# Delta phase of a two-layer network: 512-column projections and convolutions, merged key products, norms on ScalarE, new order

### What is the reference?

```python
def step(S, xs):                       # per chunk, state S per head
    u0_, w_, A_, kd_, qd_, gC_ = xs
    u = u0_ - jnp.einsum('bhcd,bhde->bhce', w_, S)
    o = jnp.einsum('bhts,bhse->bhte', A_, u) + jnp.einsum('bhcd,bhde->bhce', qd_, S)
    S = jnp.exp(gC_)[..., None, None] * S + jnp.einsum('bhcd,bhce->bhde', kd_, u)
    return (S, o)
...
G = jnp.cumsum(gc, -1)
diff = G[..., :, None] - G[..., None, :]
M = jnp.where(strict, bc[..., :, None] * jnp.exp(diff) * jnp.einsum('nbhtd,nbhsd->nbhts', kc, kc), 0.0)
A = jnp.where(incl, scale * jnp.exp(diff) * jnp.einsum('nbhtd,nbhsd->nbhts', qc, kc), 0.0)
Tinv = jax.scipy.linalg.solve_triangular(I + M, jnp.broadcast_to(I, M.shape), lower=True)
u0 = jnp.einsum('nbhts,nbhsd->nbhtd', Tinv, bc[..., None] * vc)
w = jnp.einsum('nbhts,nbhsd->nbhtd', Tinv, (bc * jnp.exp(G))[..., None] * kc)
kd = jnp.exp(G[..., -1:] - G)[..., None] * kc
qd = scale * jnp.exp(G)[..., None] * qc
...
qkvz = hidden_states @ W_qkvz          # q, k, v, z of every head
xp = jnp.pad(mixed, ((0, 0), (K_CONV - 1, 0), (0, 0)))          # mixed: q, k, v
mixed = silu(sum((conv_w[:, j] * xp[:, j:j + T, :] for j in range(K_CONV))))
q = _l2norm(q); k = _l2norm(k)         # x * rsqrt(sum(x * x) + eps)
o = _chunk_gated_delta_rule(q, k, v, g, beta)
xg = o * silu(z)
xg = xg * rsqrt(mean(xg * xg, -1) + 1e-06) * norm_weight
return xg.reshape(B, T, -1) @ W_out
```

### What does the change do?

- Projections of q, k and v are made for two chunks at a time, one half of the column groups in each turn, with 512 columns to a matmul instead of 256. They read the resident input and not the copy of one chunk. ScalarE copies each result with one instruction of 512 columns; the convolution's instructions have 512 columns instead of 256 and are half as many; the tanh of its result goes to a tile of its own.
- The products keys x keys and keys x queries of a batch come from one matmul of 256 columns (two of 128 before).
- GpSimd no longer squares q and k, and TensorE no longer sums the squares against a column of ones. TensorE turns q as well as k, and ScalarE squares the turned rows and sums along them. The same is done for the norm of the output, which was a GpSimd square and a VectorE sum.
- The first level of the inverse is no longer made from four 128x128 turns of M and a predicated copy, but from a 32x32-block transpose of the compact M on VectorE.
- The decay to the end of the chunk is applied to the update (ScalarE, four 128-column copies with a scale) and not to the keys (GpSimd); the state update is two matmuls of 256 columns instead of four of 128. The scale of v moves from VectorE to ScalarE (four 128-column copies).
- All bodies have a new order; level 3 of the inverse and the turn of v go from the turn of chunk i to the next one.

```diff
-            def project(i, p, ct):
-                j = ct // 2
-                if ct == 0:
-                    pe.wait_ge(ld_h[p], 16 * (i // 2 + 1))
-                    pe.wait_ge(ld_wqkv, weights_count(i))
-                out = bank[j][:, (ct % 2) * B * P:(ct % 2 + 1) * B * P]
...
+            def project(s0, ct, done):
+                c0 = s0 % CH
+                pe.wait_ge(ld_wqkv, 16 * (s0 // CH + 1))
                 for k in range(KT):
-                    mm = pe.matmul(out, w_qkv[:, k, ct * P:(ct + 1) * P], h_in[p][:, k].rearrange("p b t -> p (b t)"),
+                    mm = pe.matmul(bank[ct % 2][:], w_qkv[:, k, ct * P:(ct + 1) * P], sh.h[:, k, bass.ds(c0 * (B * P), 2 * B * P)],
                                    start=(k == 0), stop=(k == KT - 1))
-                mm.then_inc(pe_proj, 1)
+            def project_a(i, p):
+                need(pe, dve_rhs, i)
+                if isinstance(i, int) and i == 0:
+                    pe.wait_ge(act_ra, 2)
+                project(pair(i, p), 2 * p, pe_pa)
...
+            def keys_tokens(n, pn):
+                pe.wait_ge(dve_sq, n + 1)
+                need(pe, dve_s, n - 1)
+                for a, side in enumerate((kt, qt)):
+                    for b in range(B):
+                        mm = pe.transpose(bank[4][:, (a * B + b) * P:(a * B + b + 1) * P], side(pn, b), ident)
+                mm.then_inc(pe_kt, 1)
+            def keys_keys(n, pn):
+                need(pe, dve_o, n - 1)
+                for b in range(B):
+                    mm = pe.matmul(bank[5][:, b * 256:(b + 1) * 256], kt(pn, b), qkv[pn][:, 0:2, b, :], start=True, stop=True)
+                mm.then_inc(pe_kqk, 1)
...
-                def keys_tokens():
-                    pe.wait_ge(dve_qkv, 2 * i + 1)
-                    if prev2:
-                        pe.wait_ge(dve_s, i - 1)
-                    for b in range(B):
-                        pe.transpose(bank[4][:, b * P:(b + 1) * P], kt(p, b), ident)
-                    pe.wait_ge(pl_sq, i + 1)
-                    for a in range(2):
-                        for b in range(B):
-                            mm = pe.matmul(bank[4][:, 256 + a * B + b:257 + a * B + b], squares[:, a, b, :], ones,
-                                           start=True, stop=True)
-                    mm.then_inc(pe_k, 1)
-                def keys_keys():
-                    if prev2:
-                        pe.wait_ge(dve_o, i - 1)
-                    for b in range(B):
-                        pe.matmul(bank[5][:, b * P:(b + 1) * P], kt(p, b), kt(p, b), start=True, stop=True)
-                    for b in range(B):
-                        mm = pe.matmul(bank[5][:, (B + b) * P:(B + b + 1) * P], kt(p, b), qt(p, b), start=True, stop=True)
-                    mm.then_inc(pe_kkq, 1)
...
-                def turn_m():
-                    pe.wait_ge(dve_m, i + 1)
-                    if prev:
-                        pe.wait_ge(dve_t, TURNS * i)
-                    for m in range(M):
-                        mm = pe.transpose(bank[6][:, cols(m)], m_neg[p][:, m, :], ident)
-                    mm.then_inc(pe_lev_e, 1)
...
+            def state_update(n, pn):
+                pe.wait_ge(act_ue, n + 1)
+                for b in range(B):
+                    mm = pe.matmul(bank[4][:, b * 256:(b + 1) * 256], k_tok[pn][:, b, :],
+                                   u_end[:, b * RATIO:(b + 1) * RATIO, :].rearrange("p r e -> p (r e)"), start=True, stop=True)
+                mm.then_inc(pe_s, 1)
...
-                def state_update():
-                    pe.wait_ge(act_u, i)
-                    pe.wait_ge(pl_kd, i)
-                    if cur:
-                        pe.wait_ge(act_k, i + 1)
-                    for m in range(M):
-                        mm = pe.matmul(bank[4][:, cols(m)], k_dec[q][:, m // RATIO, m % RATIO, :], u[:, m, :],
-                                       start=True, stop=True)
-                    mm.then_inc(pe_s, 1)
...
+            def body(i, p, live):
                 q = 1 - p
+                if live(1):
+                    turn_blocks(2, i - 1)
+                if live(0):
+                    keys_tokens(i, p)
+                if live(1):
+                    level_block(3, i - 1)
+                if live(0):
+                    exponents(i)
+                if live(1):
+                    keys_state(i - 1, q)
+                    grow_block(3, i - 1)
+                if live(0):
+                    keys_keys(i, p)
+                if live(1):
+                    turn_blocks(3, i - 1)
+                    turn_v(i - 1, q)
                     level_block(4, i - 1)
+                    queries_state(i - 1, q)
                     grow_block(4, i - 1)
+                if live(0):
+                    turn_decay(i)
+                    project_z(i, p, 0)
+                if live(1):
+                    turn_blocks(4, i - 1)
+                    level_pair(i - 1, q)
+                if live(0):
+                    project_z(i, p, 1)
+                if live(1):
+                    grow_pair(i - 1)
+                if live(p - 2):
+                    project_a(i, p)
+                if live(1):
+                    turn_level_half(i - 1, q)
+                if live(p - 2):
+                    project_b(i, p)
+                if live(0):
+                    turn_blocks(0, i)
+                if live(1):
+                    grow_half(i - 1)
+                if live(0):
                     level_block(1, i)
+                if live(1):
+                    updates(i - 1)
+                if live(2):
+                    turn_output(i - 2)
+                if live(0):
                     grow_block(1, i)
+                if live(1):
+                    state_update(i - 1, q)
+                if live(0):
+                    turn_blocks(1, i)
+                if live(1):
+                    attend(i - 1, q)
+                if live(0):
                     level_block(2, i)
+                if live(2):
+                    project_output(i - 2, 0)
+                if live(0):
                     grow_block(2, i)
+                if live(2):
+                    project_output(i - 2, 1)
             turns(pe, body)
...
+            def raw_copy(s0, t, projected, count, done):
+                c0 = s0 % CH
+                act.wait_ge(projected, count)
+                act.activation(raw[:, t, :, bass.ds(c0 * P + 3, 2 * P)].rearrange("p b (c t) -> p b c t", c=2),
+                               bank[t % 2][:].rearrange("p (c b t) -> p b c t", c=2, b=B), ACT.Copy).then_inc(done, 1)
+            def conv_tanh(j, count):
+                act.wait_ge(dve_conv, count)
+                act.activation(tanh[j][:].rearrange("p a b t -> p (a b t)"), conv[j][:].rearrange("p a b t -> p (a b t)"),
+                               ACT.Tanh, scale=0.5).then_inc(act_conv, 1)
+            def square_sums(n):
+                need(act, pl_rn, 2 * n - 1)
+                for a, side in enumerate((1, 0)):
+                    for b in range(B):
+                        ins = act.activation(square[:, a, b], bank[4][:, (a * B + b) * P:(a * B + b + 1) * P], ACT.Square,
+                                             accum_out=norms[:, side, b:b + 1])
+                ins.then_inc(act_sq, 1)
+            def value_rows(n, pn):
+                act.wait_ge(pe_v, n + 1)
+                act.wait_ge(pl_sc, 4 * n + 1)
+                need(act, dve_rhs, n)
+                for m in range(M):
+                    ins = act.activation(v_beta[:, m, :], bank[3][:, cols(m)], ACT.Copy, scale=beta_r[pn][:, m // RATIO, m % RATIO:m % RATIO + 1])
+                ins.then_inc(act_vb, 1)
+            def compact_m(n, pn):
+                act.wait_ge(dve_m, n + 1)
+                for b in range(NB):
+                    rows = slice(SB * b, SB * (b + 1))
+                    ins = act.activation(head_cols(m_cmp[rows]), m_neg[pn][rows, :, rows], ACT.Copy)
+                ins.then_inc(act_mc, 1)
+            def expand_first(n):
+                act.wait_ge(dve_r0, n + 1)
+                for b in range(NB):
+                    rows = slice(SB * b, SB * (b + 1))
+                    ins = act.activation(blk_rows[rows, :, rows], head_cols(r_first[rows]), ACT.Copy)
+                ins.then_inc(act_rx, 1)
+            def update_ends(n, pn):
+                act.wait_ge(pe_u, n + 1)
+                act.wait_ge(ld_end[pn], 16 * (n // 2 + 1))
+                for m in range(M):
+                    ins = act.activation(u_end[:, m, :], bank[3][:, cols(m)], ACT.Copy,
+                                         scale=gate_end[pn][:, 0, m // RATIO, m % RATIO:m % RATIO + 1])
+                ins.then_inc(act_ue, 1)
+            def gated_sums(n):
+                act.wait_ge(pl_gt, n + 1)
+                need(act, pl_on, 2 * n - 1)
+                for m in range(M):
```

(189 more changed lines are left out.)

972 lines of the change are left out of this document (362 added, 610 removed).

### What does the profiler show before the change?

The page is one execution under the profiler, slowest core; times in us unless marked ns, Lnnn a source line. Parts: engine busy times, 40 slices in busy tenths (PEclk is TensorE's granted clock), DMA queues, the critical chain, the costliest instruction groups (busy, mean ns, idle before and its releaser), DMA issues. The chain is left out here.

```text
span 5342.5 us, 106807 instructions
## 1 busy us (share of the span) xinstructions
PE 4699.4 (88%) x33390; PEld 2897.7 (54%) x33390; DVE 3979.5 (74%) x9003; ACT 2336.7 (44%) x6484; POOL 1351.1 (25%) x1984
## 2 busy tenths in 40 slices
PE   4888988988888988988888988985679999999799
PEld 3566666666666666666666666664512222222345
DVE  5788888888888888888888888885577776676333
ACT  0444454444444454444444444442125454455221
POOL 0233333333333333333333333332100000000111
PEclk6899999999999999999999999997779999999899
DMA  2000000000000000000000000000010000000000
GB/s 68 16 19 11 18 16 11 18 11 18 18 11 18 15 15 16 11 18 15 15 18 11 18 17 11 18 11 17 15 25 12 13 12 13 13 12 7 36 8 8
DMA packets 122939, 87.08 MB, mean 16 GB/s; under 512 B 49201, under 2 KB 115761, under 8 KB 122434
## 3 DMA queue, kind: packets, MB, share of 16 engines
q1 hardware_dynamic: 122818, 85.54, 5.6%
HBM read 41.82 MB, written 6.03 MB: 9 GB/s over the span
## 5 line engine op out<-in xcount | busy, mean ns | idle before, releaser
L1757 DVE TENSOR_REDUCE half_max<-m_ps 128x1 f32<-128x512 f32 x1024 | 688.9, 688 | 287.6 <-PE m_ps L1594 285.2
L975 DVE SCALAR_TENSOR_TENSOR conv<-raw,taps,conv 128x256 f32<-128x256 f32 x1536 | 757.2, 539 | 0.0
L1690 ACT ACTIVATE probs<-s_ps 128x1024 f32<-128x1024 f32 x512 | 496.6, 1021 | 520.7 <-PE s_ps L1607 518.9
L520 PE MATMUL bank<-h_in,w_qkv 128*128 128x256 f32 x2048 | 581.2, 407 | 11.0 <-DMA h_in<-h_res 11.0
L1625 PE MATMUL pv_ps<-probs,v_unit 128*32 128x512 f32 x2048 | 522.9, 606 | 0.4 <-ACT probs L1690 0.4
L1594 PE MATMUL m_ps<-k_rows,q_rows 96*128 96x512 bf16 x1024 | 409.4, 400 | 41.0 <-DMA k_rows<-ones_row 28.9
L988 DVE COPY_PREDICATED z_neg<-block_masks_sb,bank 128x512 f32<-128x512 int32 x512 | 375.1, 733 | 63.0 <-PE bank L541 62.5
L880 ACT ACTIVATE r_blk<-bank 32x128 f32<-32x128 f32 x1536 | 406.3, 265 | 13.6
L520 PEld LDWEIGHTS bank<-h_in,w_qkv 128*128 128x128 f32 x2048 | 349.6, 190 | 107.1 <-issue 62.3
L1150 POOL TENSOR_TENSOR squares<-qkv 128x512 f32<-128x512 f32 x128 | 138.7, 1084 | 1019.6 <-DVE qkv L980 1019.6
L876 ACT ACTIVATE r_cmp<-bank 128x128 f32<-128x128 f32 x512 | 141.4, 276 | 548.1 <-PE bank L555 548.1
(11 more groups left out here) (264 smaller groups left out, 9611.2 us busy)
## 6 DMA issues: line engine op xcount, KB each, us to landing
h_in<-h_res SPq DMA_DIRECT2D x128, 256.0 KB, 2.5
q_rows<-qk_rows SPq DMA_DIRECT2D x288, 32.0 KB
w_qkv<-in_L_attn_W_qkvz SPq DMA_DIRECT2D x16, 512.0 KB, 4.0
w_z<-in_L_attn_W_qkvz SPq DMA_DIRECT2D x16, 256.0 KB, 2.9
w_out<-in_L_attn_W_out SPq DMA_DIRECT2D x16, 256.0 KB, 3.1
wmod<-in_L_wmod SPq DMA_DIRECT2D x2, 1536.0 KB, 8.1
qk_rows<-qk_parts SPq DMA_DIRECT2D x16, 192.0 KB, 2.2
k_rows<-qk_rows SPq DMA_DIRECT2D x144, 16.0 KB
```

The source lines that it names most:

```text
L520: mm = pe.matmul(out, w_qkv[:, k, ct * P:(ct + 1) * P], h_in[p][:, k].rearrange("p b t -> p (b t)"), start=(k == 0), stop=(k == KT - 1))
L975: dve.scalar_tensor_tensor(dst, src, w, dst, ALU.mult, ALU.add).then_inc(dve_conv, 1)
L1690: act.activation(probs[slot % 2][:, 2 * pair:2 * pair + 2, :].rearrange("p h q -> p (h q)"), s_ps[pair][:], ACT.Exp, scale=float(HD) ** -0 ...
L1757: dve.tensor_reduce(half_max[:, n // 32, n // 2 % 16, n % 2:n % 2 + 1], m_ps[n % 2][:], AX.X, ALU.max).then_inc(red, 1)
```

### How long did it take before?

| | before |
|---|---|
| device time, median of 3 | 5338.84 us (5336.63 to 5349.26) |
| profiled execution | 5344.29 us, span 5342.5 us |
| busy over the span | TensorE 88%, VectorE 74%, ScalarE 44%, GpSimd 25% |
| mean granted TensorE clock | 0.933 of full speed |

### What was expected?

The prediction took TensorE to bound the delta phase: 5339 us less 305 for its removed work and 50 for shorter waits, other phases untouched, gave 4985 us, between 4860 and 5140 us.

### Faster or slower?

The kernel now needs 10.0% less time.

The changed kernel takes 4805.54 us (4797.89 to 4810.77, 4 runs) beside 5337.74 us for the kernel before: ratio 0.8998, 95% interval 0.8979 to 0.9016. The profiled execution's span is 4806.3 us.

A forecast was written before the change was run, and what follows sets the result against it.

The forecast's parts named there:

- The direction: Whole kernel: faster by over 0.3% with chance 0.91, within 0.3% 0.02, slower 0.07.
- the claim that TensorE sets the pace: Delta phase: TensorE is the bound, with 24.5 us of work in a turn of 27.4 us.
- The sum for TensorE's work: Delta phase: TensorE loses 2.4 us of work a turn, times 128 turns, 305 us.
- I take 0.4 us a turn from the 2.8 us of waits: TensorE's idle time in the delta phase: VectorE answers its waits sooner, about 50 us in all.
- the removed sums of squares and turns: TensorE, a turn: sums of squares save 0.95 us, the turn of M 0.6; two turns of q add about 0.3.
- merged key products 0.7 us less: TensorE, a turn: two matmuls of 256 columns, about 1.1 us, replace two groups of some 0.94 us each.
- 512-column projections 0.4 us less: TensorE's projections: 4.5 us a turn falls to about 4.1, at the rate of the 512-column matmul.
- VectorE's relief: VectorE in the delta phase: its work falls from 22.8 to some 18.5 us a turn.
- Wider convolutions: VectorE: eight convolution instructions a turn, 0.65 us each, instead of sixteen of 0.5 us, about 3 us less.
- The strongest way to the other side: All 12 new ScalarE operations become TensorE waits, 3.2 us against 2.4 gained: about 5440 us; slower overall had chance 0.07.

### Why the kernel got 532 us faster and not 354

The direction was right, and so was the claim that TensorE sets the pace. The size was wrong. The sum for TensorE's work came out right (2.4 us a turn forecast, 2.4 measured) by luck: 1.1 us were forecast for wider matmuls whose width is worth nothing, the removed work was priced at 1.25 us and is worth some 0.8, and 1.2 us came from the clock, which the forecast left out.

**Main cause: the new order took away TensorE's waits and, with them, a half-clocked stretch in every turn.** Before, TensorE was idle 2.8 us of a turn of 27.4 us and the mean granted clock was 0.95; after, 0.9 us of 23.05 and 1.00. Moving one 0.73 us VectorE copy ahead of two others in the kernel before, with no work changed, gave 229 of the 532 us (5115 us). Of the 1.9 us a turn that it saved, 0.7 were idle time and 1.2 busy time: the matmuls behind the wait had run at 1.2 GHz. Putting the same copy late in the changed kernel gave 5393 us, slower than the kernel before: 2.9 us of wait a turn and 1.7 us by the clock (granted clock 0.93). These two runs show the cause in both directions; the 229 us are the part of the gain that is shown outright.

**Step that failed: "I take 0.4 us a turn from the 2.8 us of waits".** The prediction treated the waits as a remainder that follows the engines' loads, and looked neither at which operation stood ahead of the late one nor at the 0.95 in the clock's column, which was in its own rows. The waits fell by 1.9 us a turn, and 1.2 us more came back by the clock. On the clock, the Trainium skill ("TensorE: Matmul & The Clock Gate", part 1) says that TensorE's clock is gated to half when it has not been busy enough lately, and that a wait paid again in every iteration brings the cost back each time. The trace agrees: the clock reads 0.50 behind the 1.14 us wait in each turn. The same page puts the penalty of the ramp to full clock at under 1% of a typical kernel's span; here the fall comes back in every turn, and the measured 1.2 us of 27.4 is 4% of a turn.

**Step priced too high: the removed sums of squares and turns.** The prediction gave them 0.95 - 0.3 + 0.6 = 1.25 us a turn, from the busy times of their rows. With four one-column matmuls and four 128x128 turns put back, the changed kernel took 144.5 us more, 1.12 us a turn, though their rows add up to 1.55 us. That is without the two turns of q that the change adds; with them the removal is worth an estimated 0.8 us a turn, about 105 us. It counts in full only in the new order: in the old one with the copy moved, leaving out the four turns of M and adding the new first level gave 18 us in place of 56, since TensorE then waited for the operands of the level.

**Step that failed: merged key products 0.7 us less, 512-column projections 0.4 us less.** With the key products in four matmuls of 128 columns again and the projections in 256 columns, the changed kernel took 4806.9 us against 4805.5, so the widths are worth nothing. The old key products seemed dear because they ran in the half-clocked stretch: 1.92 us a turn in the kernel before, 1.32 us with the one copy moved and nothing else; put back into the changed kernel they took 1.16 us against 1.13 merged. The merge leaves the number of columns as it is. For the projections, 0.4 us was read from a comparison of busy times of groups, which count the last part of each group though the next group already runs; eight matmul instructions of 256 columns in one group take 1.99 us and four of 512 take 1.98. What the change does alter is that the projections stand in two groups a turn instead of four. Measured from start to next start they took 4.05 us a turn with the copy moved and 3.74 in the changed kernel, and 3.76 with the 256 columns put back, so the width is not the reason for these 0.3 us; that the fewer groups are was not tried.

**VectorE's relief: no part of the gain that could be found.** The forecast was 22.8 to 18.5 us a turn, and it fell to 18.3. Wider convolutions were to be 3 us of that, but split again they gave back only 0.9. With these 0.9 us put back the changed kernel took 4805.7 us, and in the old order with the copy moved, half of the convolution left out gave 38 us, though VectorE went from 92% to 81% busy.

**The strongest way to the other side did not happen.** The fear was that 12 new ScalarE operations of 0.27 us would all turn into TensorE waits. ScalarE did rise, to 17.6 us a turn (forecast about 17; its own terms, 13.4 and 16 operations of 0.27 us, give 17.7), and one of its new operations does hold TensorE: the decayed update, 0.57 us a turn. The 3.2 us feared were priced as if TensorE had nothing else to do meanwhile.

**What stays open.** The moved copy gives 229 us and the removed work about 105 us. Of the other 200 us, 1.2 us a turn are TensorE's idle time (2.15 us with the copy moved, 0.94 in the changed kernel) and 0.3 the closer projections. VectorE's load and the new first level are ruled out as the single cause of the idle time, in the old order (38 and 18 us). What is left is the rest of the new order, with turns, level products and growing spread between longer matmul groups; that was argued from these exclusions and not isolated. Two rivals were not tried. GpSimd's work that went to ScalarE is one. The other is a collision: with the copy moved, VectorE's products for M take 625 ns an instruction, and 347 ns in the changed kernel, where GpSimd no longer squares beside them.

### What carries over to other kernels?

Where engines run fixed orders in a software pipeline, take each wait of the pacing engine and look at what stands ahead of its releaser in the releaser's own queue: one copy in the wrong place cost 4.3% here. Read the granted clock in slices of a turn before pricing any row; a group that lies behind a wait may be priced at half clock, and what it then costs belongs to the wait. Removed work on the pacing engine becomes time only if the operands of what follows are already there, and the row of a short group can overstate it (1.55 us of rows, 1.12 us of time here). Instructions twice as wide save nothing by their width where the group takes the same time (1.98 and 1.99 us here).

### What did the runs show of the hardware?

- In the kernel before, 0.95 us of one-column matmuls and then a wait of 1.14 us were followed by about 3.4 us at half clock in each turn of 27.4 us. With the copy moved, the same one-column matmuls and a wait of 0.51 us left the clock at 1.00, as did a wait of 0.89 us elsewhere in the turn. In the changed kernel with the copy put late, a wait of 2.94 us without such matmuls ahead of it was followed by the half clock too. Whether the one-column matmuls help the clock to fall was not tried.
- An activation that also sums along the row has a second instruction behind it, a read of the accumulator, of 207 ns (176 of them, 36.4 us per 1000), so that the squares with their sums follow each other at 0.25 to 0.31 us, as two instructions each.
- VectorE was slowed beside GpSimd. In the kernel before with the copy moved, VectorE's four m_neg products, with both inputs in SBUF, take 2.23 us while GpSimd squares the gated output (mean 625 ns an instruction), and 1.14 us where they don't meet (kernel before, 2012.72 us; mean 389 ns):

```profile
2021.18 2.23 DVE L1062 SCALAR_TENSOR_TENSOR m_neg<-decay,beta_r,kkq 128x128 f32<-128x128 f32 x4
...
2021.70 1.04 POOL L1178 TENSOR_TENSOR gated_sq<-gated 128x512 f32<-128x512 f32 x1
```

The Trainium skill ("SBUF — State Buffer", "Who interferes with whom") says that a VectorE instruction with two SBUF inputs contends with a GpSimd instruction that reads SBUF, and that the lock on the port pair they share is exclusive. The trace agrees: the two together need 1.1 us more, about the 1.04 us of the GpSimd operation. What it cost in the kernel's time was not tried.
